# Transposing the next rows ahead of both halves of the mixtures, in an attention and mixture-of-experts layer

## What was changed

All four engines get another order in the first half. TensorE transposes the next rows ahead of the mixtures, and the halves of the mixtures wait each for its own result buffer. GpSimd no longer repeats the last channels of `xn`: ScalarE does, straight before it reads the transposed rows. ScalarE takes the root for image 2 ahead in the step before, copies the transposed second rows ahead of the attended ones, and scales five values before these copies, two after, then one, then two. VectorE does the statistics and moments of the next rows behind the second moments, the normalisation ahead of `split_o`, and the k map behind the split of the next rows; of the experts' weights it now makes the low part in two steps of four.

```diff
 GpSimd
-            def repeat_last(rows, ready, done, s, k):
-                reach_alone(pool, pool_passed, (ready, s.n(k + 1)))
-                copy_on(pool, rows[:, :, C:CX], rows[:, :, P:C]).then_inc(done, 1)
...
-                if batches(s, 1):
-                    repeat_last(xn, xn_ok, xn_twice, s, 1)
...
-                if parts(s, 0) and s.slot(0, U) != 2:
+                if parts(s, 0) and s.slot(0, U) < 2:
                     split_low(pool, pool_passed, s, 0)
 VectorE
-                for k, stage in ((-3, moments2), (-3, invert2), (-3, normalise2), (-5, store_gap),
-                                 (1, statistics), (-2, split_o),
-                                 (1, moments), (0, q_map), (1, invert), (-4, add_bias), (-5, add_region), (1, normalise),
+                for k, stage in ((-3, moments2), (1, statistics), (1, moments), (-3, invert2), (-3, normalise2), (-5, store_gap),
+                                 (0, q_map), (1, invert), (1, normalise), (-2, split_o), (-4, add_bias), (-5, add_region),
                                  (-4, largest), (-5, own_ranks), (-1, lambda s, k: own_heads(s, k, 0)), (-4, experts),
-                                 (-5, sum_places), (0, k_map), (-1, lambda s, k: own_heads(s, k, 1)),
-                                 (1, split_x_low), (-4, one_hot),
+                                 (-5, sum_places), (-1, lambda s, k: own_heads(s, k, 1)),
+                                 (1, split_x_low), (0, k_map), (-4, one_hot),
                                  (-2, residual), (-2, statistics2)):
...
-                    if stage is residual and parts(s, 0) and s.slot(0, U) == 2:
+                    if stage is residual and parts(s, 0) and s.slot(0, U) >= 2:
 ScalarE
+            def spread1(s, k):
+                reach(act, mv_ok, s.n(k + 1))
+                reach(act, rstd_ok, s.n(k))
+                act.activation(std1[:, :], mv[:, s.slot(k, 2), :, 1], ACT.Sqrt, scale=1.0 + EPS_LN, bias=eps[:, 0:1]).then_inc(std_ok, 1)
+            def copy_attended(s, k):
+                reach(act, orow_ok, s.n(k + 1))
+                reach(act, xt_ps_ok, at_most(s.n(k + 2 + 1), BATCH))
+                attended = orow_ps.rearrange("p (j c) -> p j c", j=J)
+                act.activation(o_rows[:, :, 0:C], attended, ACT.Copy)
+                act.activation(o_rows[:, :, C:CX], attended[:, :, P:C], ACT.Copy).then_inc(orow_copied, 1)
+            def copy_x2t(s, k):
+                reach(act, x2_ps_ok, s.n(k + 1))
+                reach(act, xl_ok, at_most(s.n(k + 4 + 1), BATCH))
+                act.activation(x2t[:, 0, :], xt_ps[:, 0, :], ACT.Copy)
+                act.activation(x2t[0:CB, 1, :], xt_ps[0:CB, 1, :], ACT.Copy).then_inc(x2t_ok, 1)
...
                 if batches(s, 1):
+                    reach(act, xn_ok, s.n(1 + 1))
+                    act.activation(xn[:, :, C:CX], xn[:, :, P:C], ACT.Copy).then_inc(xn_twice, 1)
+                    copy_xt(s, 1)
+                    split_x_high(s, 1)
                 if batches(s, 0):
...
-                    scale_v(s, VX_POOL, VX_POOL + 1)
+                    scale_v(s, VX_POOL, VX_POOL + 5)
+                if batches(s, -3):
+                    copy_x2t(s, -3)
+                if batches(s, -1):
+                    copy_attended(s, -1)
                 if batches(s, 0):
+                    scale_v(s, VX_POOL + 5, VX_POOL + 7)
                 if batches(s, -2):
...
                 if batches(s, 0):
-                    scale_v(s, PIECES - 2, PIECES)
+                    scale_v(s, VX_POOL + 7, VX_POOL + 8)
+                if batches(s, 2):
+                    spread1(s, 2)
+                if batches(s, 0):
+                    scale_v(s, VX_POOL + 8, PIECES)
 TensorE
-            def mix_kv(s, k):
+            def mix_kv(s, k, h):
                 reach(pe, k_ok, s.n(k + 1))
-                for h in range(2):
-                    reach(pe, kvbd_ok[h], s.n(k))
+                reach(pe, kvbd_ok[h], s.n(k))
...
-                                 (-1, mix_kv), (1, transpose_x), (-1, lambda s, k: apply_q(s, k, 0)),
+                                 (1, transpose_x), (-1, lambda s, k: mix_kv(s, k, 0)), (-1, lambda s, k: mix_kv(s, k, 1)),
+                                 (-1, lambda s, k: apply_q(s, k, 0)),
                                  (-2, project_out), (-3, transpose_x2), (-1, lambda s, k: apply_q(s, k, 1))):
```

More of the change, by code:

```diff
@@ L1006, in step_a @@
                     ins.then_inc(v_ok, 1)
[L1007 to L1010, removed]
+                if batches(s, 1) and s.number() is not None and s.number() < 0:
+                    spread1(s, 1)
                 if parts(s, 0):
@@ L1014, in step_a @@
                     split_part(part, 0)
+                if batches(s, 1):
+                    reach(act, xn_ok, s.n(1 + 1))
+                    act.activation(xn[:, :, C:CX], xn[:, :, P:C], ACT.Copy).then_inc(xn_twice, 1)
+                    copy_xt(s, 1)
+                    split_x_high(s, 1)
                 if batches(s, 0):
@@ L1019, in step_a @@
                         act.wait_ge(dve_made, DVE_CONSTANTS)
-                    scale_v(s, VX_POOL, VX_POOL + 1)
-                if batches(s, 1):
-                    copy_xt(s, 1)
-                    split_x_high(s, 1)
-                if batches(s, 0):
[L1025 to L1038, removed]
+                    scale_v(s, VX_POOL, VX_POOL + 5)
[3 more added lines that the diff above has]
+                    copy_attended(s, -1)
+                if batches(s, 0):
+                    scale_v(s, VX_POOL + 5, VX_POOL + 7)
                 if batches(s, -2):
@@ L1106, in project_q @@
                 ins.then_inc(q_ps_ok, 1)
-            def mix_kv(s, k):
+            def mix_kv(s, k, h):
                 reach(pe, k_ok, s.n(k + 1))
-                for h in range(2):
-                    reach(pe, kvbd_ok[h], s.n(k))
+                reach(pe, kvbd_ok[h], s.n(k))
                 reach(pe, vx_pool, s.n(k + 1))
                 reach(pe, vx_act, s.n(k + 1))
[L1115 to L1121, removed]
+                for j in range(J):
+                    for g in range(HALF // PAIR):
+                        c = slice(h * HALF + g * PAIR, h * HALF + (g + 1) * PAIR)
+                        ins = pe.matmul(mix_ps[h][g * PAIR:(g + 1) * PAIR, :], ks[:, j, c], vx[:, j, :, c],
+                                        start=j == 0, stop=j == J - 1, tile_position=(0, g * PAIR))
+                ins.then_inc(mix_ok[h], 1)
             def project_out(s, k):
```

## The program it belongs to

```python
def attention(x):                                   # x: 32, 16 pieces, 16, 192
    xn = layernorm(layernorm_c(x)) * gamma + beta
    q, k, v = split(xn @ w_qkv, 3)
    q, k = relu(q) + 1e-6, relu(k) + 1e-6           # 12 heads of 16
    kv = einsum('bhnwd,bhnwe->bhnde', k, v)         # one 16x16 sum per piece and head
    kv = einsum('ij,bhjde->bhide', w_piece, kv)     # mixtures of the pieces
    return einsum('bhnwd,bhnde->bhnwe', q, kv) @ w_out + b_out

x = x + attention(x)
t = layernorm(x)                                    # as tokens
logits = t @ W_router + expert_bias                 # top 2 of 8, softmax
x = x + shared_expert(t) + sum(weight * routed_expert(t))
```

## The kernel as it stood

| | |
|---|---|
| time, median of 3 (lowest to highest) | 1168.29 us (1168.03 to 1168.42) |
| the profiled execution: time, span | 1169.01 us, 1167.2 us |
| TensorE busy | 1049.5 us, 90% of the span |
| VectorE busy | 833.6 us, 71% |
| ScalarE busy | 573.8 us, 49% |
| GpSimd busy | 611.3 us, 52% |
| 200 to 250 us: TensorE, VectorE, ScalarE, GpSimd busy | 46.5, 43.2, 36.7, 41.4 us |

### Its profile

How to read it: one execution, slowest core, us unless ns; L and a number is a source line. 1 busy time by engine, 2 the same in 40 slices (tenths; PEclk the granted TensorE clock), 3 DMA queues, 4 the chain that set the end, 5 groups by cost and what they waited for, 6 DMA issues and landing times.

```text
span 1167.2 us, 31379 instructions
## 1 busy us (share of the span) xinstructions
PE 1049.5 (90%) x8681; PEld 911.0 (78%) x8682; DVE 833.6 (71%) x2261; ACT 573.8 (49%) x1378; POOL 611.3 (52%) x904
## 2 busy tenths in 40 slices
PE   2999999999999985399999999999999999999997
PEld 2666665666666653399999999899999999999997
DVE  4688788888888778255555555555555568888888
ACT  2777776777767763133333333333333333433332
POOL 3358888888888876455555555555555530000000
PEclk9999999999999996699999999999999999999999
DMA  2442222222322222122222222222222225555554
GB/s 56 134 134 73 80 84 71 66 72 79 88 63 73 76 68 74 39 65 69 65 67 68 67 68 67 68 67 68 63 67 68 67 67 172 168 166 165 163 166 126
DMA packets 144165, 102.85 MB, mean 88 GB/s; under 512 B 62226, under 2 KB 137300, under 8 KB 144084
## 3 DMA queue, kind: packets, MB, share of 16 engines
q1 hardware_dynamic: 126932, 69.56, 22.0%
q0 software_dynamic: 17152, 32.27, 9.0%
HBM read 62.11 MB, written 39.65 MB: 87 GB/s over the span
## 4 chain that ended last, share of the span: by engine, by line
PE 55%; issue 3%; DMA 1%; DVE 0%; POOL 0%; ACT 0%; SPq 0%; POOLq 0%; DVEq 0%
PE bank L1076 31%; PE bank L1244 15%; PE bank L1255 6%; PE bank L1222 4%; DMA y_rows<-vx,tile_dest 1%; DMA vx<-xn_rows,tile_ids 0%; DMA vx<-xn_rows 0%; POOL table L578 0%; DVE ol L911 0%; ACT oh L1055 0%; DVE vx L936 0%; DVE vx L951 0%; DVE vx L924 0%; DVE vx L946 0%; DVE xl L915 0%
## 5 line engine op out<-in xcount | busy, mean ns | idle before, releaser
L1055 ACT ACTIVATE oh<-bank 128x384 fp32r<-128x384 f32 x200 | 98.2, 491 | 320.0 <-PE bank L1255 318.3
L626 POOL DMA_INDIRECT y_rows<-vx,tile_dest x136 | 133.7, 983 | 169.1 <-DMA y_rows<-vx,tile_dest 108.5
L978 ACT ACTIVATE vx<-vs,piece 128x384 f32<-128x384 f32 x320 | 175.0, 606 | 76.1 <-PE bank L1119 76.1
L931 DVE TENSOR_TENSOR vx<-vx,bank 128x384 f32<-128x384 f32 x200 | 110.8, 554 | 139.4 <-ACT vx L1064 119.2
L1244 PE MATMUL bank<-wd,oh 128*128 (+1 forms) x600 | 175.7, 347 | 2.4 <-DVE ol L911 2.3
L1076 PE MATMUL bank<-wa_h,xh 128*128 (+1 forms) x400 | 153.8, 384 | 26.0 <-issue 26.0
L578 POOL DMA_INDIRECT table<-ids,place x128 | 127.1, 993 | 56.3 <-issue 31.1
L619 POOL DMA_INDIRECT vx<-xn_rows,tile_ids x133 | 128.0, 963 | 48.2 <-issue 38.1
L1064 ACT ACTIVATE vx<-bank 128x384 f32<-128x384 f32 x200 | 98.3, 492 | 99.7 <-PE bank L1076 99.7
L911 DVE TENSOR_TENSOR ol<-bank,oh 128x384 fp32r<-128x384 f32 x200 | 111.5, 557 | 42.7 <-ACT oh L1055 40.0
L946 DVE TENSOR_REDUCE vx<-bank 128x192 f32<-128x384 f32 x200 | 111.4, 557 | 38.7 <-PE bank L1244 38.7
(11 more groups left out here) (192 smaller groups left out, 2275.1 us busy)
## 6 DMA issues: line engine op xcount, KB each, us to landing
vx<-y_rows SPq DMA_DIRECT2D x64, 192.0 KB, 2.5
vx<-xn_rows SPq DMA_DIRECT2D x64, 128.0 KB, 2.2
xin<-in_x_dram SPq DMA_DIRECT2D x32, 192.0 KB, 2.5
res_rows<-res SPq DMA_DIRECT2D x32, 192.0 KB, 2.7
xn_rows<-xn SPq DMA_DIRECT2D x32, 192.0 KB
xin<-res_rows SPq DMA_DIRECT2D x64, 96.0 KB, 2.1
out_dram<-vx SPq DMA_DIRECT2D x64, 96.0 KB, 1.7
table<-fill SPq DMA_DIRECT2D x5, 832.0 KB, 5.0
```

Of the source, the lines that this page charges most:

```text
L626: pool.indirect_dma_start(y_rows, bass.IndirectOffsetOnAxis(ap=tile_dest[:, slot:slot + 1], axis=0), yo[:, slot, :], None).then_inc(y_put[ ...
L978: ins = act.activation(vx[:, :, i, :], vs[:, :, :], ACT.Copy, scale=piece[:, i:i + 1])
```

## On the chip

The kernel now needs 9.5% more time.

The changed kernel takes 1278.83 us (median of 4 runs, 1275.32 to 1284.62) against 1168.36 us before: a ratio of 1.0949, 95% interval 1.0901 to 1.0996. It is 110.5 us slower. The profiled execution took 1275.32 us, its span is 1273.5 us. The forecast of 1214 us had the side right and the size wrong.

What follows compares the result with a forecast made beforehand. It took TensorE as nearly full in the first half, with late next rows lengthening a step from about 13.3 to typically 14.8 us: 1.5 us over some 31 steps, about 46 us slower, so 1214 us, between 1180 and 1242.

Steps and rivals of the forecast that it cites:

- the side: Whole kernel: the change makes it slower, chance 0.83, against faster 0.13 and same 0.04.
- Both old gaps can close, for 1.38 us of a step: TensorE, first half: idle 0.70 us ahead of next rows' transposes and 0.68 us ahead of attended rows' transposes can go.
- The load behind the residual sum makes the next rows late: First half: the load waits for the residual sum's buffer, lands 2.5 us later, and VectorE's whole queue stands behind it.
- The late residual sum of the forecast: First half: the residual sum ends 5.98 us after the mixtures, giving a step of 16.3 us.
- The repeated columns take 0.3 us: First half, now on ScalarE: between normalisation and transposes, the repeated columns add 0.3 us to the step's chain.
- The mixtures take 3.6 us: TensorE, first half: the mixtures end the step's chain and last 3.6 us, from 3.63 us read before the change.
- its sum of 14.2 us: First half: a step from mixtures to mixtures when the residual sum ends only 3.9 us after the mixtures.
- The strongest way to the other side, 1124 us: First half: load and VectorE's queue get ahead, both gaps close without a new one, 1.38 us in 32 steps; faster 0.13.

## Looking back

### Why the side was right and the size wrong

The main cause: with the transposes of the next rows ahead of the mixtures, TensorE has to wait in every step for rows that were ready in time behind the mixtures, 82.5 us in all where it had waited 9.3 us; and in 26 of 30 steps its clock falls to 1.2 GHz in that wait, in the transposes behind it or in the first microsecond of the mixtures, so that the mixtures take 162.7 us instead of 118.0. With only the transposes put back behind the mixtures, the changed kernel took 1159.77 us against 1278.83 us.

*Both old gaps can close, for 1.38 us of a step.* That was one step's reading. The 0.70 us ahead of the transposes of the next rows stood in a step with such a wait, and only 14 of 31 steps had one: over the first half both gaps were 31.6 us, some 1.0 us in a step. The gap ahead of the transposes of the attended rows did close: 22.3 us before, 1.6 us after. The other one grew. With the transposes put back behind the mixtures both are nearly closed, yet a step fell only from 13.17 to 12.76 us: 13.4 us of new waiting came up ahead of the mixtures themselves, for ScalarE's last scaled values.

*The load behind the residual sum makes the next rows late.* Right in its mechanism, and incomplete. The forecast added up a step, from the end of the mixtures to the end of the next ones: the residual sum that frees the buffer, the load, VectorE's stages, the repeated columns, the transposes, the mixtures. In one step of the changed kernel (mixtures' end at 286.65 us of the trace, the next mixtures' end at 303.81 us):

| term | forecast, us | measured, us |
|---|---|---|
| mixtures' end to residual sum's end | 5.98 in one step, 3.9 in the next | 3.92 |
| load: residual sum's end to statistics | 2.5 | 2.52 |
| statistics to the end of the normalisation | 3.3 | 3.24 |
| repeated columns, to the transposes | 0.3 | 0.77 |
| transposes | 0.6 | 1.01 |
| mixtures | 3.6 | 5.70 |
| sum | 16.3 and 14.2, 14.8 as typical | 17.16 |

The late residual sum of the forecast, 5.98 us behind the mixtures, was a step of the kernel before; in the changed kernel it ended 3.4 to 4.1 us behind them in nearly every step.

VectorE's queue stood behind the load as expected: in the same step the root for the second normalisation was ready at 291.84 us, but its reciprocal began at 293.91 us, behind the statistics that waited for the load. The Trainium skill says that VectorE and ScalarE take their queues strictly in order (page "TensorE: Matmul & The Clock Gate", section "Architectural detail: the array is 16× 32×32, not 1× 128×128"); the trace agrees, with these 2.1 us. With a fifth image buffer, so that the load comes a step earlier, the kernel took 1238.26 us.

*The repeated columns take 0.3 us.* Their copy does, but it stands in ScalarE's queue behind the split of a part of the expert weights, which ended at 296.72 us in this step, 0.4 us behind the normalisation. The forecast had not looked at ScalarE's queue. With the split moved behind the copies the kernel took 1260.02 us, with the earlier load as well 1209.89 us.

*The mixtures take 3.6 us.* This is the step that failed. The forecast priced all of TensorE's work at the durations of the kernel before, where the clock was full, though by its own sum TensorE would stand idle for longer ahead of the transposes and mixtures. In the step of the table the granted clock was 0.50 behind that idle stretch, the transposes took 1.01 us and the mixtures 5.70 us; over the first half the mixtures took 5.1 us in a step instead of 3.7. When TensorE was given 82.1 us of useless products in its wait, the mixtures went back to 116.3 us and the kernel to 1231.78 us: about 47 us of the 110.5 are the clock's. A step then took 15.03 us, close to the 14.8 us of the forecast. Part of that closeness is luck: the forecast had raised its sum of 14.2 us for late residual sums, which hardly came, and that made up for the wait in ScalarE's queue, which it had left out. So of the miss of 65 us (1278.83 against 1214), about 47 us are the clock. Some 11 us more follow from the step, which with the products was 0.23 us longer than forecast, and from the base, which was 13.17 us and not 13.3 (0.36 us in 31 steps); about 7 us stay unassigned.

*The strongest way to the other side, 1124 us* by both gaps closing, did not come up: in the 29 steps read from the trace, TensorE waited 1.8 us or more for its rows in each. The gaps to close were 31.6 us in all, so even that way the time would have been about 1137 us.

### What to carry to other kernels

When a stage is moved ahead of a long one, add up for its input, from the last event that the move does not shift, everything that stands in the queues in front of it, on every engine that touches it: here VectorE's queue held a load, and ScalarE's a split of weights, and with either one alone out of the way most of the wait stayed (58.4 and 75.0 of 82.5 us). Where such a sum says that TensorE will wait, the work behind the wait should not be priced at full clock unseen: read the granted clock by stretches in a part of the trace that has an idle time of that size. Two tests tell the costs apart: moving the stage back shows what its place costs in all, and filling the wait with useless products shows how much of that is the clock.

### What the hardware showed that was not expected

Behind a wait of 2.39 us in the changed kernel the granted clock was at one half, and it stayed there for the 1.0 us of transposes and 3.9 us of the mixtures, though TensorE was busy all that time. In 12 of 30 steps the clock was still full at the end of the wait and through the transposes, and fell only in the mixtures. And the length of the wait alone does not decide: behind waits of 2.27 us (transposes at 168.46 us) and 2.28 us (at 232.51 us) the mixtures took 5.33 and 3.63 us. Near the start, TensorE waited 3.16 us and the mixtures behind it still took 3.63 us, at a granted clock of 1.00 throughout.

```profile
68.54 0.33 PE L1091 MATMUL bank<-ident,xn 128*128 128x128 f32 x1 [3.16 <-ACT xn L1026]
...
69.12 3.63 PE L1123 MATMUL bank<-vx,ks 128*32 128x512 f32 x24
```

The runs do not show what made these steps different. And TensorE's added work paid for itself: 82.1 us more of it made the kernel 47 us faster.
